# Message stage of a graph network: gates, messages and bias in double-buffered PSUM, one buffer of sums

**Profile.** The page is one execution under the profiler, slowest core; times in us unless marked ns, Lnnn a source line. Parts: engine busy times, 40 slices in busy tenths (PEclk is TensorE's granted clock), DMA queues, the critical chain, the costliest instruction groups (busy, mean ns, idle before and its releaser), DMA issues. The chain is left out here.

```text
span 2422.7 us, 36760 instructions
## 1 busy us (share of the span) xinstructions
PE 2037.5 (84%) x9303; PEld 1140.0 (47%) x9304; DVE 1567.1 (65%) x3808; ACT 1211.0 (50%) x1924; POOL 843.8 (35%) x901
## 2 busy tenths in 40 slices
PE   4777779999999997599999999996954767877797
PEld 2333435555555454477777777774641222222224
DVE  6999832311121233477777777774478999999996
ACT  2489812322222222355555454552545778778786
POOL 3677800011121223577777777773000000000000
PEclk8999789999999999799999999998976999899997
DMA  5300010010000010233333333333000000000000
GB/s 179 110 1 1 1 28 2 5 3 1 6 2 1 6 27 21 76 106 103 102 106 103 101 102 103 99 103 58 1 6 1 1 1 9 9 1 9 9 1 21
DMA packets 130493, 98.42 MB, mean 41 GB/s; under 512 B 77115, under 2 KB 115598, under 8 KB 130098
## 3 DMA queue, kind: packets, MB, share of 16 engines
q0 software_dynamic: 22848, 70.61, 10.4%
q1 hardware_dynamic: 103942, 22.74, 5.1%
q10 hardware_dynamic: 3564, 3.40, 0.4%
HBM read 89.41 MB, written 20.03 MB: 45 GB/s over the span
## 5 line engine op out<-in xcount | busy, mean ns | idle before, releaser
L1005 PE MATMUL cv_py<-counts,part 125*128 125x500 fp8e4 (+1 forms) x2800 | 536.4, 353 | 0.7 <-ACT cv_W L1119 0.7
L1355 POOL DMA_INDIRECT gm_hs<-table,gm_slot x416 | 450.0, 1082 | 182.7 <-issue 100.8
L1900 PE MATMUL at_pn<-at_w,heads 125*65 125x500 f32 (+1 forms) x700 | 349.2, 609 | 105.4 <-DVE at_w L2141 104.9
L1387 PE MATMUL gm_pg<-gm_W,gm_hid 128*128 128x256 f32 x1664 | 388.5, 387 | 0.0
L1005 PEld LDWEIGHTS cv_py<-counts,part 125*128 125x128 f16 x2800 | 257.8, 98 | 274.0 <-issue 5.2
L1387 PEld LDWEIGHTS gm_pg<-gm_W,gm_hid 128*128 128x128 f32 x1664 | 308.7, 190 | 82.6 <-issue 44.6
L1420 ACT ACTIVATE gm_high<-gm_gate 128x1024 f16<-128x1024 f32 x104 | 109.9, 1057 | 261.4 <-DVE gm_gate L1455 261.4
L779 PE MATMUL cs_acc<-cs_oh_k,cs_oh_s 128*125 128x500 bf16 x547 | 172.2, 436 | 70.9 <-DVE cs_oh_k L732 39.6
L2141 DVE SCALAR_TENSOR_TENSOR at_w<-at_e,counts 125x500 f32<-125x500 f32 (+1 forms) x350 | 212.4, 624 | 13.6 <-ACT at_e L2006 11.6
L2097 DVE SCALAR_TENSOR_TENSOR at_best<-at_masks,logit,at_best 125x500 f32<-125x500 f32 (+1 forms) x336 | 212.1, 676 | 0.8 <-ACT at_masks L1976 0.8
L1461 DVE SCALAR_TENSOR_TENSOR gm_low<-gm_gate,gm_high 128x1024 f16<-128x1024 f32 x104 | 127.5, 1226 | 125.2 <-ACT gm_high L1420 116.7
(11 more groups left out here) (315 smaller groups left out, 3085.5 us busy)
## 6 DMA issues: line engine op xcount, KB each, us to landing
gm_attr_t<-attr_t SPq DMA_DIRECT2D x416, 32.0 KB
attr_t<-in_edge_attr_t POOLq DMA_DIRECT2D x1, 12500.0 KB, 43.5
edge_all<-pairs SPq DMA_DIRECT2D x416, 1.0 KB, 1.6
gm_hs<-table,gm_slot POOLq DMA_INDIRECT x416
X<-in_x ACTq DMA_DIRECT2D x5, 625.0 KB
table<-X SPq DMA_DIRECT2D x6, 500.0 KB
out<-at_y POOLq DMA_DIRECT2D x6, 500.0 KB, 8.2
pairs<-nat SPq DMA_DIRECT2D x1, 768.0 KB
```

The costliest lines, as they stand in the source:

```text
L1005: m = nc.tensor.matmul(py[:, (L * NG + g) % 2, h, 0:k * P], part[:, i, h * 128:(h + 1) * 128], C[:, i, s0 * P:(s0 + k) * P], start=first a ...
L1355: p.indirect_dma_start(out=hs[:, q, j, :], out_offset=None, in_=dram["table"], in_offset=bass.IndirectOffsetOnAxis(ap=slot[:, q, j:j + 1], ...
L1387: m = nc.tensor.matmul(pg[:, j, :], hid[:, q, j % 2, i, j // 2 * ET:(j // 2 + 1) * ET], W2[:, i, :], start=False, stop=False, skip_group_c ...
L1900: nc.tensor.matmul(pn[:, n % 2, 0:k * P], H[:, i, n % 2, :], w[:, u % WB, 0:k * P], start=first, stop=last).then_inc(used, 1)
```

**Timings so far.**

| | before |
|---|---|
| time, median of 3 | 2420.61 us |
| the profiled execution: its time, its span | 2424.47 us, 2422.7 us |
| busy in the whole span: PE, DVE, ACT, POOL | 84%, 65%, 50%, 35% |
| message stage, by the timeline | about 980 us to 1673 us |
| 1030 to 1130 us, in it: PE, DVE, ACT, POOL busy | 100.0, 73.9, 51.6, 72.7 us |
| granted TensorE clock there | 1.00 |
| 1530 to 1630 us: PE, DVE, ACT, POOL busy | 97.5, 72.9, 49.0, 71.6 us |

**Computes.**

```python
gate = sigmoid(silu(rbf @ W1 + b1) @ W2 + b2)          # 50000 x 256
msg  = gate * h[src]                                   # gather of 50000 rows
aggr = segment_sum(msg, dst, num_segments=3125)        # sums by target node
upd  = silu(concatenate([h, aggr], axis=-1) @ U1 + c1) @ U2 + c2
```

**Modification.** The gates' PSUM tile gets a second buffer and the tile in SBUF goes: tanh, message and both halves work on PSUM, in place. The bias is copied there by ScalarE from a tile with b2 on every partition (`fill`), one group ahead of the second product; the bias product and the operations that split b2 go. Four products with zeros open the gates' banks once. The sums keep one PSUM buffer. VectorE copies the slot numbers for the gathers, two groups ahead, and clears `aggr`. The lists of steps have other leads and orders.

```diff
--- before.py
+++ after.py
@@ -1280,45 +1280,39 @@
         W1 = sb("W1", [2 * AT, D], F32)
         W2 = sb("W2", [128, 2, D], F32)
         b1 = sb("b1", [128, 2], F32)
-        b2f = sb("b2f", [3, D], F32)
-        b2r = sb("b2r", [3, D], F32)
-        b2h = sb("b2h", [3, D], BF16)
-        b2p = sb("b2p", [3, 2, D], BF16)
-        eye3 = sb("eye3", [3, 3], F32)
-        ones = sb("ones", [3, ET], BF16)
+        b2 = sb("b2", [ET, 1, D], F32)
         iota = sb("iota", [ET, ET], I16)
+        none = sb("none", [3, BANK], BF16)
         edge = tab["edge"]
         slots = sb("slots", [ET, NT], U32)
         slot = sb("slot", [ET, 2, EG], U32)
         lane = sb("lane", [ET, NT], F32)
         attr_t = sb("attr_t", [2 * AT, 2, EG // 2 * ET], F32)
         hid = sb("hid", [128, 2, 2, 2, EG // 2 * ET], F32)
-        gate = sb("gate", [ET, 2, EG, D], F32)
         hs = sb("hs", [ET, 2, EG, D], F32)
 
-        msg = gate
         high = sb("high", [ET, 2, EG, D], F16)
         low = sb("low", [ET, 2, EG, D], F16)
         oh = sb("oh", [ET, 2, EG, ET], F16)
         aggr = tab["aggr"]
         ph = pb("ph", [128, 2, 2, EG // 2 * ET])
-        pg = pb("pg", [ET, EG, D])
-        pa = pb("pa", [P, 2, EG, D])
-        loaded, const, chain = map(sem, ("loaded", "const", "chain"))
+        pg = pb("pg", [ET, 2, EG, D])
+        pa = pb("pa", [P, EG, D])
+        loaded, const, cleared, begun, filled = map(sem, ("loaded", "const", "cleared", "begun", "filled"))
         attr_in = [sem("attr_in0"), sem("attr_in1")]
         gathered = [sem("gathered0"), sem("gathered1")]
         first_done, hid_done, second_done, gated, lanes, onehot, msg_done, summed, added, slotted = map(
             sem, ("first", "hid", "second", "gated", "lanes", "onehot", "msg", "summed", "added", "slots"))
         slots_seen, loads_seen, highd, lowd = map(sem, ("slots_seen", "loads_seen", "high", "low"))
         NLOAD = 6
-        NCONST = 6
+        NCONST = 3
         with nc.Block() as block:
             @block.sync
             def _(sp):
                 for i in range(2):
                     sp.dma_start(W1[i * AT:(i + 1) * AT, :], dram["L2_gnn_W1"]).then_inc(loaded, 16)
                 sp.dma_start(W2[:], dram["L2_gnn_W2"].rearrange("(h p) o -> p h o", p=128)).then_inc(loaded, 16)
-                sp.dma_start(b2f[:], dram["L2_gnn_b2"].partition_broadcast(3)).then_inc(loaded, 16)
+                sp.dma_start(b2[:, 0, :], dram["L2_gnn_b2"].partition_broadcast(ET)).then_inc(loaded, 16)
                 with nc.allow_non_contiguous_dma(reason="256 numbers, once"):
                     sp.dma_start(b1[:, 0:1], dram["L2_gnn_b1"][0:128].rearrange("(p a) -> p a", a=1)).then_inc(loaded, 16)
                     sp.dma_start(b1[:, 1:2], dram["L2_gnn_b1"][128:256].rearrange("(p a) -> p a", a=1)).then_inc(loaded, 16)
@@ -1335,34 +1329,28 @@
 
             @block.gpsimd
             def _(p):
-                p.memset(ones[:], 1.0).then_inc(const, 1)
-                p.memset(aggr[:], 0.0).then_inc(const, 1)
-                p.memset(eye3[:], 0.0).then_inc(const, 1)
-                p.wait_ge(const, 3)
-                p.affine_select(out=eye3[:], in_=eye3[:], compare_op=ALU.not_equal, fill=1.0, base=0,
-                                pattern=[[-1, 3]], channel_multiplier=1).then_inc(const, 1)
+                p.memset(none[:], 0.0).then_inc(const, 1)
+                p.tensor_copy(slots[:], edge[:, :, 0]).then_inc(const, 1)
                 p.iota(iota[:], pattern=[[1, ET]], base=0, channel_multiplier=0).then_inc(const, 1)
-                p.tensor_copy(slots[:], edge[:, :, 0]).then_inc(const, 1)
                 p.wait_ge(const, NCONST)
 
                 def gather(g, q, h):
-                    need(p, msg_done, g - 1)
-                    p.tensor_copy(slot[:, q, :], slots[:, bass.ts(g, EG)]).then_inc(slotted, 1)
-
                     p.wait_ge(slotted, g + 1)
                     p.sem_inc(slots_seen, 1)
                     for j in range(EG):
                         p.indirect_dma_start(out=hs[:, q, j, :], out_offset=None, in_=dram["table"],
                                              in_offset=bass.IndirectOffsetOnAxis(ap=slot[:, q, j:j + 1], axis=0)
                                              ).then_inc(gathered[q], 16)
-                skewed(p, NEG, [(1, gather)])
+                skewed(p, NEG, [(0, gather)])
 
             @block.tensor
             def _(pe):
+                pe.wait_ge(const, NCONST)
+                for q in range(2):
+                    for j in range(0, EG, 2):
+                        nc.tensor.matmul(pg[:, q, j:j + 2, :].rearrange("p j f -> p (j f)"), none[:, 0:ET], none[:],
+                                         start=True, stop=True).then_inc(begun, 1)
                 pe.wait_ge(loaded, 16 * NLOAD)
-                pe.wait_ge(const, NCONST)
-
-                pe.wait_ge(chain, 11)
 
                 def first(g, q, h):
                     pe.wait_ge(attr_in[q], (h + 1) * (16 * EG))
@@ -1374,33 +1362,29 @@
                                                  start=True, stop=True)
                     m.then_inc(first_done, 1)
 
-                def bias(g, q, h):
-                    need(pe, gated, g)
-                    for j in range(0, EG, 2):
-                        nc.tensor.matmul(pg[:, j:j + 2, :].rearrange("p j f -> p (j f)"), ones[:],
-                                         b2p[:].rearrange("p a f -> p (a f)"), start=True, stop=True)
-
                 def second(g, q, h):
                     pe.wait_ge(hid_done, g + 1)
+                    pe.wait_ge(filled, g + 1)
                     for j in range(EG):
                         for i in range(2):
-                            m = nc.tensor.matmul(pg[:, j, :], hid[:, q, j % 2, i, j // 2 * ET:(j // 2 + 1) * ET], W2[:, i, :],
+                            m = nc.tensor.matmul(pg[:, q, j, :], hid[:, q, j % 2, i, j // 2 * ET:(j // 2 + 1) * ET], W2[:, i, :],
                                                  start=False, stop=False, skip_group_check=True)
                     m.then_inc(second_done, 1)
 
                 def add_up(g, q, h):
                     pe.wait_ge(lowd, g + 1)
                     pe.wait_ge(onehot, g + 1)
-                    need(pe, added, (g - 1) * EG)
+                    need(pe, added, g * EG)
                     for j in range(EG):
-                        nc.tensor.matmul(pa[:, q, j, :], oh[:, q, j, 0:P], high[:, q, j, :], start=True, stop=False)
-                        m = nc.tensor.matmul(pa[:, q, j, :], oh[:, q, j, 0:P], low[:, q, j, :], start=False, stop=True)
+                        nc.tensor.matmul(pa[:, j, :], oh[:, q, j, 0:P], high[:, q, j, :], start=True, stop=False)
+                        m = nc.tensor.matmul(pa[:, j, :], oh[:, q, j, 0:P], low[:, q, j, :], start=False, stop=True)
                     m.then_inc(summed, 1)
-                skewed(pe, NEG, [(1, first), (-2, add_up), (0, bias), (0, second)])
+                skewed(pe, NEG, [(1, first), (-2, add_up), (0, second)])
 
             @block.scalar
             def _(a):
                 a.wait_ge(loaded, 16 * NLOAD)
+                a.wait_ge(begun, EG)
 
                 def hidden(g, q, h):
                     a.wait_ge(first_done, g + 1)
@@ -1411,37 +1395,30 @@
 
                 def gates(g, q, h):
                     a.wait_ge(second_done, g + 1)
+                    a.activation(pg[:, q], pg[:, q], ACT.Tanh, scale=0.5).then_inc(gated, 1)
+
+                def fill(g, q, h):
                     need(a, lowd, g - 1)
-                    a.activation(gate[:, q, :, :], pg[:], ACT.Tanh, scale=0.5).then_inc(gated, 1)
+                    a.copy(pg[:, q], b2[:].broadcast_to((ET, EG, D))).then_inc(filled, 1)
 
                 def upper(g, q, h):
                     a.wait_ge(msg_done, g + 1)
                     need(a, summed, g - 1)
-                    a.activation(high[:, q, :, :], msg[:, q, :, :], ACT.Copy, scale=64.0).then_inc(highd, 1)
-                skewed(a, NEG, [(-1, upper), (1, hidden), (0, gates)])
+                    a.activation(high[:, q, :, :], pg[:, q], ACT.Copy, scale=64.0).then_inc(highd, 1)
+                skewed(a, NEG, [(0, gates), (1, fill), (2, hidden), (0, upper)])
 
             @block.vector
             def _(v):
                 v.wait_ge(const, NCONST)
                 v.wait_ge(loaded, 16 * NLOAD)
 
-                n = [0]
-
-                def link(ins):
-                    n[0] += 1
-                    ins.then_inc(chain, 1)
-                    v.wait_ge(chain, n[0])
-                b2one = b2p[:, 0, :]
-                link(v.tensor_copy(b2h[:], b2f[:]))
-                link(v.tensor_scalar(b2one, b2h[:], eye3[:, 0:1], None, ALU.mult))
-                for part in (1, 2):
-                    link(v.tensor_tensor(b2f[:], b2f[:], b2h[:], ALU.subtract))
-                    link(v.tensor_copy(b2h[:], b2f[:]))
```

(17 more changed lines are left out.)

**Estimate beforehand.** The prediction took the loop of tanh, ScalarE's fill and second product to bound the step at 5.93 us instead of 6.38; 0.45 us times 104 gave 47 us, plus 1 us at the start: 2373 us, range 2358 to 2402.

**Effect.** The kernel now needs 1.6% less time.

The changed kernel took 2385.1 us (median of 4 runs, 2381.7 to 2387.7), the kernel before 2424.7 us: the ratio is 0.9836, 95% interval 0.9813 to 0.9859, so 39.6 us faster. 2385 lies in the range given. A fourth run of the kernel before (2428.9 us) has joined the three known ahead of the prediction, which puts its median 4 us higher.

The account below looks back on a forecast made before the run.

Parts of the forecast that it names:

- TensorE sets the step at first, the others stand near: Message stage before the change: TensorE sets the 6.38 us step in its first stretch; later VectorE and GpSimd are as near.
- TensorE's round without the bias product: TensorE in the message stage: without the bias product it needs 5.73 us a group.
- VectorE's round at 5.5 us: VectorE in the message stage: sums fill its wait, the copy costs perhaps 0.3 us; 5.5 stays below the new step.
- the ways to the other side: VectorE: message and lower part 1.7 us, bare register loads 0.4 more; round 6.85, kernel near 2470; slower by over 0.5%: 0.07.
- The loop of tanh, fill and second product sets the new step, 5.93 us: ScalarE and TensorE, message stage: 3.75 us second product to tanh, tanh 1.03, fill 1.05, wake-up 0.1; just above TensorE's 5.73.
- GpSimd at 5.4 us, below the limit: GpSimd in the message stage: without the copy of slot numbers it falls to some 5.4 us a group, below the step.
- VectorE pays nothing for PSUM: VectorE reads PSUM at no extra price: 1024 elements took 1224 ns from PSUM, 1225 from SBUF.
- The sum: Whole kernel: 6.38 - 5.93 = 0.45 us a group, times 104 = 47 us, and 1 us off for the start: 2373 us.
- the start: Stage start: the bias chain goes, but VectorE clears the sums before the first gather; 1 us taken off.

**Why the prediction was right, and where it was off.**

The main cause of the measured 39.6 us: the step of a group fell from 6.37 to 6.01 us, 36.8 us over the stage, because the change lifts three limits that stood within 0.25 us of each other. TensorE lost the bias product (6.26 us of work a group, now 5.60). VectorE lost its 1.18 us wait for the upper half to the sums of the group before. GpSimd, whose round was 6.48 us in the second half of the stage, lost the copy of slot numbers, and its gathers are no longer held by VectorE. The new limit is VectorE's round: 5.93 us of its own, 6.01 with what it waits for a tanh that itself hangs on VectorE's one-hots two groups earlier; with VectorE's one idle wait moved away the step was 5.80 us. What shows each: with the bias put back on TensorE the kernel took 2422.8 us (0.9983 of before), with VectorE's old order 2406.3 us (0.9911, step 6.24), with messages in SBUF and the copy on GpSimd 2470.1 us (1.0189). These don't add up, as each limit alone holds the step. GpSimd's part is the least separated: the copy alone put back on GpSimd gave 2361.8 us, so taking it away was no part of the gain, and messages in SBUF without it were not run.

**TensorE sets the step at first, the others stand near: right as far as the trace can tell.** The tanh came every (1324.0 - 1010.1) / 50 = 6.28 us in the first half of the stage before and every (1654.3 - 1330.2) / 50 = 6.48 in the second. In the first half TensorE had no wait to speak of, but neither had VectorE, except for the upper half (1.2 us a group), which its own order of message, ScalarE's upper half and lower half brings about; which of the two held the other is not shown. In the second half a mean gather took 1121 ns instead of 1047, GpSimd waited for no other engine, and VectorE now and then for its rows. Waits of the kernel before, 1330 to 1660 us, 51 groups:

```profile
POOL gm_hs L1355 <- issue: 50.4, 153, 2.2
POOL gm_hs L1355 <- POOL gm_slot L1350: 40.1, 51, 0.8
...
DVE gm_gate L1455 <- DMA gm_hs<-table,gm_slot: 5.2, 6, 1.3
```

TensorE's round without the bias product, forecast at 5.73 us, was 5.60: besides the 0.53 from bias product to second product the short gap ahead of the bias product goes too. It was not the limit either way.

**VectorE's round at 5.5 us: the step that failed.** Its own work measured 5.93 us, 6.01 with the loop through TensorE. The sum had put the copy of slot numbers at 0.3 us and the register loads ahead of the sums at nothing; the loads stood only among the ways to the other side, with 0.4. From the start of the message to that of the sums it is 2.04 and 2.17 us in turn, and 1.21 once VectorE's wait for its own message ahead of the copy is moved to GpSimd. So 0.83 and 0.96 us were lost: 0.23 by the wait (message to copy 1.38, then 1.15), the rest behind the copy, where nothing long runs to hide the loads. That the bare time is the loads is read from the list, where besides them only the wait for TensorE's sums stands. It isn't that wait: the last product of the sums ended at 1307.13 and 1312.99 us by the profile, 0.64 and 0.95 us ahead of the additions. The loads were not measured alone. Moving VectorE's wait alone took the kernel to 2362.0 us (0.9731).

**The loop of tanh, fill and second product sets the new step, 5.93 us: right in kind, not the limit in the changed kernel.** ScalarE fills the gates' PSUM with the bias right behind a tanh, the next second product waits for that fill, and the next tanh for the product. This loop measured 5.81 us once VectorE's round was shortened; the forecast charged 1.03 for the tanh ahead of the fill, and the two follow each other at 0.92. So the forecast step of 5.93 lay between this loop's 5.81 and VectorE's 6.01, and the time came near partly by luck: the loop was forecast 0.12 us too long, VectorE's round 0.43 us too short, and the second, which was not expected to matter, set the step.

**GpSimd at 5.4 us, below the limit: right, and lower still.** With 945 ns a gather, four need 3 x 1.25 + 0.95 = 4.7 us, and it waits 1.3 us a group for slot numbers; it is no limit. That messages in PSUM would take VectorE off GpSimd's back was not foreseen. The Trainium skill states it (SBUF — State Buffer, section "Who interferes with whom"): a VectorE instruction with two SBUF inputs contends with a GpSimd instruction that reads SBUF, and one with at most one such input, outside the two-port performance modes, does not. The run with messages in SBUF agrees: 1277 ns a gather against 953. The same section infers that two such inputs do not hold up GpSimd's generation of DMA descriptors; the gathers, whose issue was stretched to 1.6 to 1.8 us, show otherwise here, and the measurement decides.

**VectorE pays nothing for PSUM: right,** 1228 and 1213 ns for message and lower half, against 1225 for the lower half in SBUF before.

**The sum:** the forecast had 0.45 us times 104 = 47 us for the steps, measured were 0.357 times 103 = 36.8; the start gave 3.7 us where 1 was put, as neither the chain of bias operations nor the clearing of the sums is ahead of the first product any more. Most of the rest of the gap to 2373 is the 4 us by which a further run of the kernel before raised its median.

**What to carry to other kernels.**

Add up each engine's round in its own order, with waits for itself and with register loads: a wait for an engine's own last result, put ahead of a short instruction and register loads, lays both bare (0.8 to 1.0 us here); let the consumer on the other engine wait instead. Where several limits stand within a few per cent, lift them together, and look for loops that close over two groups through two engines: they can be longer than either engine's work (with the bias back on TensorE 6.37 us, against 6.26 of TensorE's own and 5.93 of VectorE's). Before moving a tile between SBUF and PSUM, ask who shares the reader's port: here it decided GpSimd's speed, not VectorE's.

**What the runs showed of the hardware.**

- A gather's issue on GpSimd that starts while VectorE runs an operation with two inputs in SBUF ends some 0.8 us after that operation: 1.61 and 1.78 us instead of 0.95. With one of the inputs in PSUM it keeps 0.95. The Trainium skill (SBUF — State Buffer, section "SBUF: two separate sides") calls the shared ports an exclusive lock for the whole instruction, and the trace agrees: held to the end, not slowed.
- A copy of 128x1024 f32 from an SBUF tile repeated four times into PSUM took ScalarE 1011 ns, as the tanh in place in PSUM (1008). The same tanh written to SBUF took 1024.
- The granted TensorE clock was 0.50 (1.2 of 2.4 GHz) from 985 to 1000 us, before and after, where TensorE had stood over 12 us ahead of its first products, and 1.00 from 1005 us to the last groups, with the matmuls recorded as busy for 92 to 100% of each stretch of some 100 us from 1030 us on. At the opening of the stage a group's second product took 5.23 us before and 5.47 after, later 3.72 and 3.62.
